# Embedding sums over a stream: eight chunks with their weights in one load, five slots, no folding on GpSimd

## The chip, the cores and the metric

The kernel runs on one core of a Trainium2 chip. The metric is the time of one execution on the device, in microseconds. The kernel before was run three times: 149.44, 149.46 and 149.66 us, median 149.46.

## What is computed

Five matrices of zeros and ones (int32, 512 rows; 12, 7500, 32, 12500 and 2500 columns) are each multiplied by a float32 table of 64 factors per column, and most results are divided by the row's number of ones:

```python
decades = d @ W_dec
decades = _norm_rows(decades, jnp.sum(d, axis=1))
movies = m @ W_mov
decades = _norm_rows(decades, jnp.sum(m, axis=1))
categories = _norm_rows(c @ W_cat, jnp.sum(c, axis=1))
persons = _norm_rows(p @ W_per, jnp.sum(p, axis=1))
companies = _norm_rows(q @ W_com, jnp.sum(q, axis=1))
return jnp.concatenate([decades, movies, categories, persons, companies], axis=1)
```

`_norm_rows` divides a row by its sum where that is not zero. Movies are not divided; the decades are divided twice, the second time by the movies' sums, so the last result needs the sum over all movie columns.

## The kernel before, in words

The index matrices lie in memory transposed. A **chunk** is 128 index columns: a tile of 128 partitions x 512 rows of the batch (int32), with 128 x 64 weights. TensorE multiplies a chunk as two halves of 256 batch rows (`multiply`, L377; one matmul shows as two records). Each chunk goes through three engines: ACT casts int32 to float32 (L252), TensorE multiplies into PSUM, and DVE adds the integers of the chunk to a running sum for the row sums (L287), four chunks in one instruction.

The work comes in **groups** of four chunks in a ring of four slots: 24 groups of persons, 4 of companies, 14 of movies. SP loads a group with two DMAs (`load`): 128 KB of weights into `w_ring` (L158), then 1 MB of indices into `idx_ring` (L163). Before it reloads a slot it waits until TensorE has multiplied (`products`) and DVE has added (`summed`) what was there (`wait_slot`, L168 to L174). The loops over rounds of four slots are hardware loops on SP, ACT, DVE and TensorE.

What does not fill a group is loose: six whole chunks (`idx_head`, 1.5 MB), and the rests of 84 persons, 68 companies and 76 movies with the 12 decades and 32 categories in ten small loads (L180, L181), issued after the first four groups. ACT casts them (L259, L261), GpSimd adds head chunks and rests into `head_sum` (L217 to L224). DVE adds the four groups of the first round, and then, before any other add, it stands in `finish("category")` until TensorE has done the category and decade sums:

```python
for s in range(SLOTS):
    add_group("person", 0, s, opens=(s == 0))
finish("category", 0)
```

`finish` is four DVE instructions in a row, each waiting for the one before: is_zero (L300), divisor (L301), reciprocal (L302), product (L305). When a matrix is complete, GpSimd folds its running sum from 2048 to 512 columns (L238), TensorE sums it over the partitions with a matmul by ones, and DVE finishes it. Persons are finished behind the company adds and companies behind the first late movie add. The last six groups of movies go to a sum of 1024 columns, `late` (L340 to L362), and the last two groups are loaded in pieces of two chunks and of one (L192). At the very end TensorE sums `late` (L387), DVE inverts it and scales the decades (L305), and SP stores that last result (L197).

## Time and profile before

| what | value |
|---|---|
| runs, median (lowest to highest) | 149.46 us (149.44 to 149.66) |
| profiled execution: span from first to last instruction | 149.0 us |
| median less that span | 0.46 us |
| DVE busy | 112.7 us, 76% |
| TensorE matmuls busy | 100.5 us, 67% |
| ACT busy | 91.2 us, 61% |
| GpSimd busy | 31.9 us, 21% |
| bytes by DMA, mean rate | 52.68 MB, 354 GB/s |
| mean granted TensorE clock | 0.937 of full speed |

All times below are in microseconds from the first instruction of one profiled execution. Busy time is the union of an engine's instructions. A share of the DMA engines near 1 means that all 16 had packets all the time. The profiled execution is known by its span alone; what lies around it is taken as the difference to the median of the runs.

### The profile page before, as it was taken

How to read it: one execution, taken by the hardware profiler on the slowest of the kernel's cores; microseconds unless marked ns; L12 is line 12 of the kernel's file. 1: busy time of each engine (PE TensorE's matmuls, PEld its weight loads, DVE VectorE, ACT ScalarE, POOL GpSimd, SP SyncE). 2: the span in 40 equal slices, each digit the busy share in tenths (PEclk: the TensorE clock that was granted, in tenths of full speed). 3: DMA queues.
4: the chain of work that ended last, by engine and by line, in shares of the span. 5: the costliest groups of instructions: out<-in, count | busy, mean ns of one | idle time of the engine just before them, and what ended most of it. 6: DMA issues, size and time to landing. Idle time of an engine off the chain costs nothing.

```text
span 149.0 us, 2416 instructions
## 1 busy us (share of the span) xinstructions
PE 100.5 (67%) x820; PEld 55.1 (37%) x820; DVE 112.7 (76%) x69; ACT 91.2 (61%) x94; POOL 31.9 (21%) x21
## 2 busy tenths in 40 slices
PE   0098502999736556675776679589987499667771
PEld 0064201755322223232332335357733244354331
DVE  0356600089999999768877888998999677999992
ACT  3375507976555756657757766775677466757640
POOL 5000000199995000000000009208100002900000
PEclk9999985558999999999999999999999959999997
DMA  4999999992889999999999999999989999998821
GB/s 119 418 418 376 239 295 415 416 391 95 288 352 407 345 416 398 414 419 413 408 415 413 410 409 419 406 418 405 413 299 342 408 424 421 397 410 290 269 75 54
DMA packets 14329, 52.68 MB, mean 354 GB/s; under 512 B 1892, under 2 KB 8036, under 8 KB 9076
## 3 DMA queue, kind: packets, MB, share of 16 engines
q1 hardware_dynamic: 14180, 52.47, 91.3%
q10 hardware_dynamic: 144, 0.13, 0.3%
q8 instruction: 4, 0.07, 0.2%
q14 instruction: 1, 0.01, 0.0%
HBM read 51.94 MB, written 0.66 MB: 353 GB/s over the span
## 4 chain that ended last, share of the span: by engine, by line
DMA 36%; DVE 29%; PE 15%; SPq 10%; issue 5%; ACT 4%; DVEq 0%; ACTq 0%
DMA idx_ring<-x_stream 30%; DVE running_person L287 14%; DMA w_short_sb<-w_short_category 6%; DVE late L348 5%; PE emb_ps_person L377 4%; ACT idxf_ring L252 4%; PE emb_ps_movie L377 3%; SPq L180 3%; SPq L158 3%; SPq L181 3%; PE emb_ps_company L377 2%; DVE inverse L302 2%; DVE late L340 2%; DVE late L354 2%; SPq L163 1%
## 5 line engine op out<-in xcount | busy, mean ns | idle before, releaser
L252 ACT CAST idxf_ring<-idx_ring 128x1024 f32<-128x1024 int32 x80 | 79.7, 1043 | 43.5 <-DMA idx_ring<-x_stream 42.3
L377 PE MATMUL emb_ps_person<-idxf_ring,w_ring 128*64 128x256 f32 x384 | 51.5, 413 | 26.8 <-ACT idxf_ring L252 26.8
L287 DVE TENSOR_TENSOR running_person<-running_person,idx_ring 128x2048 f32<-128x2048 f32 x23 | 55.9, 2430 | 9.3 <-DMA idx_ring<-x_stream 9.0
L377 PEld LDWEIGHTS emb_ps_person<-idxf_ring,w_ring 128*64 128x64 f32 x384 | 26.0, 145 | 51.5 <-ACT idxf_ring L252 32.4
L377 PE MATMUL emb_ps_movie<-idxf_ring,w_ring 128*64 128x256 f32 x224 | 29.1, 403 | 8.5 <-ACT idxf_ring L252 7.4
L377 PEld LDWEIGHTS emb_ps_movie<-idxf_ring,w_ring 128*64 128x64 f32 x224 | 15.1, 141 | 22.0 <-ACT idxf_ring L252 9.4
L287 DVE TENSOR_TENSOR running_movie<-running_movie,idx_ring 128x2048 f32<-128x2048 f32 x8 | 18.7, 2339 | 2.8 <-DMA idx_ring<-x_stream 2.4
L238 POOL TENSOR_TENSOR running_person<-running_person 128x1024 f32<-128x1024 f32 (+1 forms) x2 | 4.5, 2248 | 42.8 <-DVE running_person L287 42.7
L300 DVE TENSOR_SCALAR is_zero<-category_ps 128x256 f32<-128x256 f32 x1 | 0.4, 424 | 12.7 <-PE decade_ps L387 12.7
L377 PE MATMUL emb_ps_company<-idxf_ring,w_ring 128*64 128x256 f32 x64 | 7.7, 383 | 2.1 <-ACT idxf_ring L252 2.1
L238 POOL TENSOR_TENSOR running_movie<-running_movie 128x1024 f32<-128x1024 f32 (+1 forms) x2 | 4.5, 2245 | 20.9 <-DVE running_movie L287 20.8
L287 DVE TENSOR_TENSOR running_company<-running_company,idx_ring 128x2048 f32<-128x2048 f32 x3 | 7.8, 2585 | 0.3
L348 DVE TENSOR_TENSOR late<-late,idx_ring 128x1024 f32<-128x1024 f32 x6 | 7.4, 1226 | 0.3
L377 PEld LDWEIGHTS emb_ps_company<-idxf_ring,w_ring 128*64 128x64 f32 x64 | 4.4, 136 | 5.3 <-issue 3.4
L217 POOL COPY head_sum_person<-idxf_head 128x512 f32<-128x512 f32 x1 | 0.6, 612 | 26.4 <-ACT idxf_head L261 26.4
L259 ACT CAST idxf_short<-idx_short 84x512 f32<-84x512 int32 (+4 forms) x5 | 2.7, 613 | 5.4 <-DMA idx_short<-x_short_category 5.4
L283 DVE CAST running_person<-idx_ring 128x2048 f32<-128x2048 int32 x1 | 1.2, 1227 | 6.1 <-DMA idx_ring<-x_stream 6.1
L377 PE MATMUL category_ps<-idxf_short,w_short_sb 32*64 32x256 f32 x4 | 1.1, 649 | 7.0 <-issue 7.0
L302 DVE RECIPROCAL inverse<-divisor 128x256 f32<-128x256 f32 x3 | 5.3, 1753 | 0.1
L270 ACT CAST idxf_ring<-idx_ring 128x512 f32<-128x512 int32 (+1 forms) x6 | 4.5, 762 | 1.4 <-DMA idx_ring<-x_stream 1.4
L238 POOL TENSOR_TENSOR running_company<-running_company 128x1024 f32<-128x1024 f32 (+1 forms) x2 | 3.6, 1819 | 7.2 <-DVE running_company L287 7.1
L261 ACT CAST idxf_head<-idx_head 128x3072 f32<-128x3072 int32 x1 | 2.8, 2752 | 1.2 <-DMA idx_head<-x_head 1.2
(68 smaller groups left out, 60.7 us busy)
## 6 DMA issues: line engine op xcount, KB each, us to landing
idx_ring<-x_stream SPq DMA_DIRECT2D x40, 1024.0 KB, 7.5
w_ring<-w_stream SPq DMA_DIRECT2D x42, 128.0 KB, 5.5
idx_head<-x_head SPq DMA_DIRECT2D x1, 1536.0 KB, 11.7
idx_ring<-x_stream SPq DMA_DIRECT2D x2, 512.0 KB, 7.6
idx_ring<-x_stream SPq DMA_DIRECT2D x4, 256.0 KB, 5.7
w_head_sb<-w_head SPq DMA_DIRECT2D x1, 192.0 KB, 8.7
idx_short<-x_short_person SPq DMA_DIRECT2D x1, 168.0 KB
idx_short<-x_short_movie SPq DMA_DIRECT2D x1, 152.0 KB
```

The lines of the kernel that those rows point to most:

```text
L158: sp.dma_start(w_ring[:, s, :], w_stream[bass.ds(g, 1)].rearrange("o p w -> (o p) w")).then_inc(w_loaded[s], 16)
L180: sp.dma_start(idx_short[0:rows, i, :], x_short[name]).then_inc(idx_short_loaded, 16)
L181: sp.dma_start(w_short_sb[0:rows, i, :], w_short[name]).then_inc(w_short_loaded, 16)
L238: nc.gpsimd.tensor_tensor(r[:, 0:width], r[:, 0:width], r[:, width:2 * width], ALU.add).then_inc(folded, 1)
L252: nc.scalar.copy(idxf_ring[:, s, half], idx_ring[:, s, half]).then_inc(converted, 1)
L270: nc.scalar.copy(idxf_ring[:, s, columns], idx_ring[:, s, columns]).then_inc(piece_converted, 1)
L287: nc.vector.tensor_tensor(sums, sums, idx_ring[:, s, :], ALU.add).then_inc(summed, 1)
L302: then(nc.vector.reciprocal(out_tile, divisor[:, 0:columns]))
L340: nc.vector.tensor_tensor(late[:], idx_ring[:, s, lower], idx_ring[:, s, upper], ALU.add).then_inc(late_summed, 1)
L348: nc.vector.tensor_tensor(late[:], late[:], idx_ring[:, s, half], ALU.add).then_inc(late_summed, 1)
L354: nc.vector.tensor_tensor(late[:], late[:], idx_ring[:, s, columns], ALU.add).then_inc(late_summed, 1)
L377: last = nc.tensor.matmul(ps[h * FACTORS:(h + 1) * FACTORS, :], weights, idx[:, h * HALF:(h + 1) * HALF], start=start, stop=stop)
```

## The change

A piece of memory now holds, for each of 128 partitions, the indices of its chunks and behind them their weights, and is loaded by one DMA. The ring has five slots of eight chunks (2.36 MB, rows of 18 KB). Two head pieces of four chunks come first, into tiles of their own. The rests, decades and categories are packed by partition into two chunks (`mixed`: A holds 84 persons, 12 decades, 32 categories; B 68 companies and 60 movies) and one short one (C, 16 movies), loaded behind the first head piece. ACT casts two chunks at a time into a ring of eight units, `floats`. All loops are written out by Python lists: `PIECES` (loads), `UNITS` (casts and matmuls), `ADDS` (DVE's adds; each adds a run of chunks of one matrix). `FINISH_AFTER` and `SUM_AFTER` place the divisions and the row-sum matmuls. GpSimd only sets constants and clears the sums; the row sums of 2048 columns go to TensorE as they are. The last three slots are loaded as pieces of 6, 2, 4, 4, 2, 2, 1 and 1 chunks.

```diff
...
+A_DECADE, A_CATEGORY = REST["person"], P - ROWS["category"]
+B_MOVIE = REST["company"]
+C_ROWS = REST["movie"] - (P - REST["company"])
...
+SLOT_CHUNKS = 8
+SLOTS = 5
+UNIT = 2
+FLOAT_UNITS = 8
 GROUP = 4
-SLOTS = 4
-GX = GROUP * BATCH
-GW = GROUP * FACTORS
-HALF_GROUPS = (slice(0, GX // 2), slice(GX // 2, GX))
...
+HEAD = [Piece(run_of(("person", 4)), "head_0"), Piece(run_of(("person", 1), ("company", 3)), "head_1")]
+RING = [[run_of(("person", 8))] for _ in range(11)]
+RING += [[run_of(("person", 4), ("company", 4))], [run_of(("company", 8))], [run_of(("company", 4), ("movie", 4))]]
+RING += [[run_of(("movie", 8))] for _ in range(4)]
+LATE_FROM = len(RING)
+RING += [[run_of(("movie", n)) for n in slot] for slot in ((6, 2), (4, 4), (2, 2, 1, 1))]
...
+        if _at == 0:
+            BEFORE_SLOT[len(PIECES)] = _i - SLOTS
...
+UNITS = []
+for _i, _p in enumerate(PIECES):
+    UNITS += [(_i, c, min(UNIT, _p.n - c)) for c in range(0, _p.n, UNIT)]
+    if _i == MIXED_AFTER:
+        UNITS += [("AB", 0, 2), ("C", 0, 1)]
...
+    while _c < _p.n:
+        _name = _p.chunks[_c]
+        _n = min(2 if _late else GROUP, _p.chunks[_c:].count(_name))
+        _col = BATCH if _late and _i == N_PIECES - 1 else 0
+        ADDS.append((_i, "late" if _late else _name, _c, _n, _col))
+        _c += _n
...
+SUM_AFTER = {"person": units_until("person") + 4, "company": units_until("company") + 4,
+             "movie": UNITS_TO[max(a[0] for a in ADDS if a[1] == "movie")] + 2}
+FINISH_AFTER = {"category": 4, "person": adds_until("person") + 4, "company": adds_until("company") + 4}
...
+        ring = sb("ring", [P, SLOTS, SLOT_CHUNKS * CHUNK], I32)
+        heads = [sb(f"head_{i}", [P, p.words], I32) for i, p in enumerate(HEAD)]
+        mixed = sb("mixed", [P, 2 * BATCH + 4 * FACTORS], I32)
+        short = sb("short", [C_ROWS, CHUNK], I32)
+        floats = sb("floats", [P, FLOAT_UNITS, UNIT * BATCH])
...
-            def load_w(g, s):
-                sp.dma_start(w_ring[:, s, :], w_stream[bass.ds(g, 1)].rearrange("o p w -> (o p) w")
-                             ).then_inc(w_loaded[s], 16)
-
-            def load(g, s):
-                load_w(g, s)
-                sp.dma_start(idx_ring[:, s, :], x_stream[bass.ds(g, 1)].rearrange("o p x -> (o p) x")
-                             ).then_inc(idx_loaded[s], 16)
...
-            for s in range(SLOTS):
-                load(s, s)
-            for name, rows in SHORT.items():
-                i = SHORT_AT[name]
-                sp.dma_start(idx_short[0:rows, i, :], x_short[name]).then_inc(idx_short_loaded, 16)
-                sp.dma_start(w_short_sb[0:rows, i, :], w_short[name]).then_inc(w_short_loaded, 16)
-            sp.dma_start(w_head_sb[:], w_head).then_inc(w_head_loaded, 16)
-            sp.dma_start(idx_head[:], x_head).then_inc(idx_head_loaded, 16)
...
-            for i, (s, columns) in enumerate(TAIL_PIECES + LAST_PIECES):
-                if columns.start == 0:
-                    wait_slot(ROUNDS * SLOTS + s)
-                    load_w(ROUNDS * SLOTS + s, s)
-                sp.dma_start(idx_ring[:, s, columns], x_stream[ROUNDS * SLOTS + s, :, columns]
-                             ).then_inc(piece_loaded[i], 16)
...
+            def load(i):
+                sp.dma_start(tile_of(i), x_pieces[i]).then_inc(loaded[i], 16)
+
+            for i in range(N_PIECES):
+                before = BEFORE_SLOT.get(i, -1)
+                if before >= 0:
+                    emptied = max(k for k, p in enumerate(PIECES) if p.home == "ring" and p.slot == before)
+                    sp.wait_ge(products, UNITS_TO[emptied])
+                    sp.wait_ge(summed, ADDS_TO[emptied])
+                load(i)
+                if i == MIXED_AFTER:
+                    sp.dma_start(mixed[:], x_mixed).then_inc(mixed_loaded, 16)
+                    sp.dma_start(short[:], x_short).then_inc(short_loaded, 16)
...
-            for name, (_, extra, rest) in PLAN.items():
-                chunks = [idxf_head[:, h * BATCH:(h + 1) * BATCH]
-                          for h in range(HEAD_AT[name], HEAD_AT[name] + extra)]
-                total = head_sum[name]
...
-            for name, groups in (("person", COMPANY_ROUND * SLOTS), ("company", MOVIE_ROUND * SLOTS),
...
-                while width > BATCH:
-                    width //= 2
-                    r = running[name]
-                    nc.gpsimd.tensor_tensor(r[:, 0:width], r[:, 0:width], r[:, width:2 * width],
-                                            ALU.add).then_inc(folded, 1)
...
+            for name in ("company", "movie", "late"):
+                nc.gpsimd.memset(running[name][:], 0.0).then_inc(cleared, 1)
...
-                for half in HALF_GROUPS:
-                    nc.scalar.copy(idxf_ring[:, s, half], idx_ring[:, s, half]).then_inc(converted, 1)
...
+            for u, (i, c, n) in enumerate(UNITS):
+                if u >= FLOAT_UNITS:
+                    act.wait_ge(products, u + 1 - FLOAT_UNITS)
...
-            for s in range(SLOTS):
-                add_group("person", 0, s, opens=(s == 0))
...
-            with dve.Fori(1, PERSON_ROUNDS) as r:
-                for s in range(SLOTS):
-                    add_group("person", r, s)
-            for s in range(SLOTS):
-                add_group("company", COMPANY_ROUND, s, opens=(s == 0))
-            finish("person", 1)
-            dve.wait_ge(movie_sum_cleared, 1)
-            with dve.Fori(MOVIE_ROUND, LATE_ROUND) as r:
-                for s in range(SLOTS):
-                    add_group("movie", r, s)
...
+            for k, (i, name, c, n, col) in enumerate(ADDS):
+                dve.wait_ge(loaded[i], 16)
+                total = running[name][:, col:col + n * BATCH]
+                if k == 0:
+                    nc.vector.tensor_copy(total, indices(i, c, n)).then_inc(summed, 1)
+                else:
+                    if name in ("company", "movie", "late"):
+                        dve.wait_ge(cleared, 1 + ("company", "movie", "late").index(name))
+
+                    dve.wait_ge(summed, k)
+                    nc.vector.tensor_tensor(total, total, indices(i, c, n), ALU.add).then_inc(summed, 1)
+                if k + 1 == FINISH_AFTER["category"]:
+                    finish("category", 1)
+                    invert(decade_sum_ps)
+                    then(nc.vector.tensor_tensor(decade_mean[:], decade_emb_ps, by_factor(inverse[:, 0:QUARTERS]),
+                                                 ALU.mult))
+                if k + 1 == FINISH_AFTER["person"]:
+                    finish("person", 2)
+                if k + 1 == FINISH_AFTER["company"]:
+                    finish("company", 3)
...
+            def sum_rows(name):
+
+                pe.wait_ge(summed, adds_until(name))
...
                 for c in range(GROUP):
+                    last = multiply(sum_ps[name], ones[:], running[name][:, c * BATCH:(c + 1) * BATCH],
+                                    stop=(c == GROUP - 1))
+                last.then_inc(row_sums, 1)
...
+                    if u == len(UNITS) - 1:
+
+                        pe.wait_ge(summed, len(ADDS) - 1)
+                        sum_by_quarter(movie_sum_ps, running["late"][:, 0:BATCH], ones[:, 0:1])
...
+            pe.wait_ge(summed, len(ADDS))
+            sum_by_quarter(movie_sum_ps, running["late"][:, BATCH:2 * BATCH], ones[:, 0:1], closes=True
+                           ).then_inc(row_sums, 1)
```

How the instructions move, at three places.

**SP's queue, at the start.** Before, the last of the first four groups and the loose ends behind it (two loads of head chunks follow):

```order
L158 DMA w_ring<-w_stream 128x256
L163 DMA idx_ring<-x_stream 128x2048
L180 DMA idx_short<-x_short_person 84x512
L181 DMA w_short_sb<-w_short_person 84x64
L180 DMA idx_short<-x_short_company 68x512
L181 DMA w_short_sb<-w_short_company 68x64
L180 DMA idx_short<-x_short_movie 76x512
L181 DMA w_short_sb<-w_short_movie 76x64
L180 DMA idx_short<-x_short_decade 12x512
L181 DMA w_short_sb<-w_short_decade 12x64
L180 DMA idx_short<-x_short_category 32x512
L181 DMA w_short_sb<-w_short_category 32x64
```

and the queue's first rows now (`x_piece` is indices with weights):

```order
L196 DMA head<-x_piece 128x2304
L206 DMA mixed<-x_mixed 128x1280
L207 DMA short<-x_short 16x576
L196 DMA head<-x_piece 128x2304
L196 DMA ring<-x_piece 128x4608 x18
```

The ten loads of loose ends, of 12 to 84 partitions and with their weights apart, have become two behind the first piece, the head chunks come in pieces of their own, and the ring's slots follow at once.

**DVE, its last third.** Before, from the first late movie add:

```order
L340 TENSOR_TENSOR late<-idx_ring 128x1024
L300 TENSOR_SCALAR is_zero<-sum_ps_company 128x256
L301 TENSOR_TENSOR divisor<-sum_ps_company,is_zero 128x256
L302 RECIPROCAL inverse<-divisor 128x256
L305 TENSOR_TENSOR result_company<-emb_ps_company,inverse 128x256
L348 TENSOR_TENSOR late<-late,idx_ring 128x1024 x6
L354 TENSOR_TENSOR late<-late,idx_ring 128x1024 x2
L362 TENSOR_TENSOR late<-late,idx_ring 128x512 x4
```

and now, from the last company adds on (`ring` is a ring slot, `running_late` the late sum):

```order
L284 TENSOR_TENSOR running_company<-running_company,ring 128x2048 x4
L259 TENSOR_SCALAR is_zero<-sum_ps_person 128x256
L260 TENSOR_TENSOR divisor<-sum_ps_person,is_zero 128x256
L261 RECIPROCAL inverse<-divisor 128x256
L266 TENSOR_TENSOR result_person<-emb_ps_person,inverse 128x256
L284 TENSOR_TENSOR running_movie<-running_movie,ring 128x2048 x4
L259 TENSOR_SCALAR is_zero<-sum_ps_company 128x256
L260 TENSOR_TENSOR divisor<-sum_ps_company,is_zero 128x256
L261 RECIPROCAL inverse<-divisor 128x256
L266 TENSOR_TENSOR result_company<-emb_ps_company,inverse 128x256
L284 TENSOR_TENSOR running_movie<-running_movie,ring 128x2048 x5
L284 TENSOR_TENSOR running_late<-running_late,ring 128x1024 x10
L284 TENSOR_TENSOR running_late<-running_late,ring 128x512 x2
```

The person division stands behind four company adds as before; the company division, which stood among the late adds, stands behind four movie adds, with 17 adds still behind it; the head chunks' adds are DVE's now.

**TensorE, at the end.** Before, from the company sums:

```order
L377 MATMUL sum_ps_company<-running_company,ones 64x256 x2
L377 MATMUL emb_ps_movie<-idxf_ring,w_ring 64x256 x16
L387 MATMUL movie_sum_ps<-ones,running_movie 64x1 x8
L377 MATMUL emb_ps_movie<-idxf_ring,w_ring 64x256 x32
L387 MATMUL movie_sum_ps<-ones,late 64x1 x16
```

and now, from the last movie groups:

```order
L306 MATMUL emb_ps_movie<-floats,ring 64x256 x64
L318 MATMUL movie_sum_ps<-ones,running_movie 64x1 x32
L306 MATMUL emb_ps_movie<-floats,ring 64x256 x34
L318 MATMUL movie_sum_ps<-ones,running_late 64x1 x8
L306 MATMUL emb_ps_movie<-floats,ring 64x256 x2
L318 MATMUL movie_sum_ps<-ones,running_late 64x1 x8
```

The sum of the running movies takes 32 small matmuls where 8 stood, and the sum of the late ones is split: half of it stands ahead of the last unit's matmuls, half behind.

## Rows read from the trace of the kernel before

**Rows 1.** The page, parts 1 and 2: busy time; granted clock and GB/s in 40 slices.
```profile
PE 100.5 (67%) x820; PEld 55.1 (37%) x820; DVE 112.7 (76%) x69; ACT 91.2 (61%) x94; POOL 31.9 (21%) x21
...
PEclk9999985558999999999999999999999959999997
...
GB/s 119 418 418 376 239 295 415 416 391 95 288 352 407 345 416 398 414 419 413 408 415 413 410 409 419 406 418 405 413 299 342 408 424 421 397 410 290 269 75 54
```

**Rows 2.** Stretches: busy us of each engine, granted clock, DMA share, GB/s.
```profile
core 0: us, PE busy (x) PEld busy (x) DVE busy (x) ACT busy (x) POOL busy (x), PEclk, DMA share, GB/s
14.00:22.00 8.00, 2.96 (x26) 1.50 (x24) 2.46 (x2) 1.99 (x2) 0.00 (x0) 0.93 1.00 258
18.50:25.00 6.50, 0.00 (x0) 0.00 (x0) 0.00 (x0) 2.64 (x5) 0.00 (x0) 0.69 0.99 337
20.00:30.00 10.00, 4.81 (x32) 3.54 (x32) 0.00 (x0) 6.27 (x7) 0.86 (x2) 0.55 1.01 388
34.00:38.00 4.00, 4.00 (x32) 1.92 (x28) 3.97 (x3) 2.51 (x4) 3.92 (x3) 0.93 0.22 87
64.00:104.00 40.00, 30.46 (x266) 16.41 (x263) 34.41 (x17) 27.89 (x28) 7.30 (x4) 1.00 1.02 413
134.00:142.00 8.00, 6.10 (x54) 3.37 (x52) 7.51 (x7) 5.83 (x8) 0.00 (x0) 1.00 0.83 277
```

**Rows 3.** The chain that ended last, in order: start us, us, what.
```profile
13.54 9.00 DMA w_short_sb<-w_short_category
...
30.00 0.43 DVE is_zero L300
...
34.15 2.28 DVE running_person L287
...
67.91 7.61 DMA idx_ring<-x_stream
...
129.10 0.35 DVE is_zero L300
...
132.18 1.23 DVE late L348
...
144.55 1.26 PE movie_sum_ps L387 x32
```

**Rows 4.** DMA packets of two stretches, 4 to 12 us and 64 to 104 us.
```profile
DMA packets 848, 3.41 MB, mean 426 GB/s; under 512 B 96, under 2 KB 480, under 8 KB 480
...
DMA packets 4021, 16.51 MB, mean 413 GB/s; under 512 B 446, under 2 KB 2230, under 8 KB 2230
```

**Rows 5.** The page, part 3: fetches of instructions: packets, MB, share.
```profile
q8 instruction: 4, 0.07, 0.2%
```

**Rows 6.** Timeline of the first microseconds: start us, us, engine, line, operation.
```profile
0.75 0.39 SPq L158 DMA_DIRECT2D w_ring<-w_stream  x1
...
1.20 0.42 SPq L163 DMA_DIRECT2D idx_ring<-x_stream  x1
...
6.13 1.99 ACT L252 CAST idxf_ring<-idx_ring 128x1024 f32<-128x1024 int32 x2 [4.10 <-DMA idx_ring<-x_stream]
```

**Rows 7.** DVE's adds: line 287 by itself, and groups of instructions by shape.
```profile
L287 DVE TENSOR_TENSOR running_person<-running_person,idx_ring x23: 2291/2293/3249, 9.0 to 87.1; 128x2048 f32<-128x2048 f32 x23
...
L348 DVE TENSOR_TENSOR late<-late,idx_ring 128x1024 f32<-128x1024 f32 x6 | 7.4, 1226 | 0.3
...
L362 DVE TENSOR_TENSOR late<-late,idx_ring 128x512 f32<-128x512 f32 x4 | 2.5, 687 | 0.1
```

**Rows 8.** Timeline at full clock (67 to 70 us) and at half clock.
```profile
67.00 1.99 ACT L252 CAST idxf_ring<-idx_ring 128x1024 f32<-128x1024 int32 x2 [0.94 <-DMA idx_ring<-x_stream]
...
68.10 2.03 PE L377 MATMUL emb_ps_person<-idxf_ring,w_ring 128*64 128x256 f32 x16 [0.90 <-ACT idxf_ring L252]
...
30.76 0.24 PEld L377 LDWEIGHTS emb_ps_person<-idxf_ring,w_ring 128*64 128x64 f32 x2 [0.19 <-issue]
31.18 0.24 PEld L377 LDWEIGHTS emb_ps_person<-idxf_ring,w_ring 128*64 128x64 f32 x2 [0.19 <-issue]
```

More of the change, by code:

```diff
@@ L34 @@
 FACTORS = 64
-GROUP = 4
-SLOTS = 4
-GX = GROUP * BATCH
-GW = GROUP * FACTORS
-HALF_GROUPS = (slice(0, GX // 2), slice(GX // 2, GX))
-STREAMED = {"person": 12500, "company": 2500, "movie": 7500}
-SMALL = {"decade": 12, "category": 32}
-OUT_ORDER = ["decade", "movie", "category", "person", "company"]
-def split_rows(rows):
-    chunks, rest = divmod(rows, P)
-    return chunks // GROUP, chunks % GROUP, rest
-PLAN = {name: split_rows(rows) for name, rows in STREAMED.items()}
-N_GROUPS = sum(g for g, _, _ in PLAN.values())
@@ new lines @@
+ROWS = {"person": 12500, "company": 2500, "movie": 7500, "decade": 12, "category": 32}
+BIG = ("person", "company", "movie")
+OUT_ORDER = ["decade", "movie", "category", "person", "company"]
+WHOLE = {name: ROWS[name] // P for name in BIG}
+REST = {name: ROWS[name] % P for name in BIG}
+A_DECADE, A_CATEGORY = REST["person"], P - ROWS["category"]
+B_MOVIE = REST["company"]
+C_ROWS = REST["movie"] - (P - REST["company"])
+assert A_DECADE + ROWS["decade"] == A_CATEGORY and 0 < C_ROWS <= 32
+SLOT_CHUNKS = 8
@@ new lines, with n, words, run_of @@
+SLOTS = 5
+UNIT = 2
+FLOAT_UNITS = 8
+GROUP = 4
+@dataclass
+class Piece:
+    chunks: list
+    home: str
+    slot: int = 0
+    at: int = 0
+    @property
+    def n(self):
+        return len(self.chunks)
+    @property
+    def words(self):
+        return self.n * CHUNK
+def run_of(*parts):
+    return [name for name, n in parts for _ in range(n)]
+HEAD = [Piece(run_of(("person", 4)), "head_0"), Piece(run_of(("person", 1), ("company", 3)), "head_1")]
+RING = [[run_of(("person", 8))] for _ in range(11)]
@@ new lines @@
+assert {n: sum(p.chunks.count(n) for p in PIECES) for n in BIG} == WHOLE
+MIXED_AFTER = 0
+N_PIECES = len(PIECES)
+UNITS = []
[3 more added lines that the diff above has]
+        UNITS += [("AB", 0, 2), ("C", 0, 1)]
+FIRST_UNIT = {}
+UNITS_TO = {}
+for _u, (_i, _c, _n) in enumerate(UNITS):
+    FIRST_UNIT.setdefault(_i, _u)
+    UNITS_TO[_i] = _u + 1
+ADDS = []
+ADDS_TO = {}
+for _i, _p in enumerate(PIECES):
+    _late = _p.home == "ring" and _p.slot >= LATE_FROM
+    _c = 0
+    while _c < _p.n:
[4 more added lines that the diff above has]
+        _c += _n
+    ADDS_TO[_i] = len(ADDS)
@@ L431, in _ @@
-            multiply(emb_ps["category"], w_short_sb[0:rows, i, :], idxf_short[0:rows, i, :], start=True, stop=True)
-            multiply(sum_ps["category"], ones[0:rows, :], idxf_short[0:rows, i, :], start=True, stop=True)
-            i, rows = SHORT_AT["decade"], SMALL["decade"]
-            for j in range(QUARTERS):
-                nc.tensor.matmul(decade_emb_ps[:, j, :], idxf_short[0:rows, i, j * P:(j + 1) * P],
-                                 w_short_sb[0:rows, i, :], start=True, stop=True)
@@ new lines @@
+    rest = {name: (x[name][at[name]:], w[name][at[name]:]) for name in BIG}
+    b_movies = P - B_MOVIE
+    x_mixed = np.zeros((P, 2 * BATCH + 4 * FACTORS), np.int32)
+    blocks = [x_mixed[:, 2 * BATCH + k * FACTORS:2 * BATCH + (k + 1) * FACTORS] for k in range(4)]
+    x_mixed[0:A_DECADE, 0:BATCH], blocks[0][0:A_DECADE] = rest["person"]
+    x_mixed[A_DECADE:A_CATEGORY, 0:BATCH], blocks[1][A_DECADE:A_CATEGORY] = x["decade"], w["decade"]
+    x_mixed[A_CATEGORY:P, 0:BATCH], blocks[0][A_CATEGORY:P] = x["category"], w["category"]
```

382 lines of the change are left out of this document (140 added, 242 removed).

## The prediction

> **What bounds the kernel now.** I read the two summary parts of the page first. No engine is busy all the time (DVE 76%, TensorE 67%, ACT 61% of 149.0 us), and the line of GB/s is flat near 410 for most of the run with holes at the start, near a quarter of it, near three quarters, and at the end [rows 1]. So the kernel is a stream of loads with holes. The stretches then tell the flow from the holes [rows 2]: from 64 to 104 us the DMA engines are never free (share 1.02) at 413 GB/s, and there DVE works 34.4 of 40 us and TensorE 30.5. Between 14 and 22 us the same engines deliver 258 GB/s, between 34 and 38 us 87, between 134 and 142 us 277. The chain of waits names the causes [rows 3]. The ten small loads of loose ends end with one that lands 9 us after its issue, so ACT and TensorE come to the category sums late and DVE, which stands in front of them, begins its division only at 30.0 us; no ring slot is given back in that time, hence 87 GB/s. In the middle the chain is a load of 7.6 us, a cast, matmuls, and the next load. At the end it is DVE without a gap: the company division, then the last sums, so DVE and not the last load ends the run. The 174 whole chunks and the loose ends are some 52.0 MB; at 413 GB/s they are 126 us; some 23 us of 149 are holes, start and tail.
>
> **The change, term by term.** Time zero is the start of the span.
>
> *First landing.* The first big load was issued at 1.20 us and ACT began at 6.13 us, 4.93 us later [rows 6]. Now a load of the same 1.18 MB goes out first, where the small weights' load went (0.75 us, 0.45 earlier): about 5.6 us, between 5.2 and 6.1.
>
> *Stream.* A chunk with its weights is 128 x 576 x 4 = 0.295 MB. Rows of 18 KB in one load replace rows of 8 KB and 1 KB in two, so packets per byte fall to a quarter. No such load is in the trace. Mixed rows ran at 413 GB/s over 40 us and at 426 from 4 to 12 us [rows 4]; the ten microseconds that hold the 12 KB rows of the old head gave 388 [rows 2]. I take 424, near the upper end, since fewer packets speak for it, and keep 388 and 426 as ends. The ring is then refilled without holes. A slot holds 2.36 MB, 5.57 us of stream, and four others are queued behind it; a slot is empty some 5.5 us after landing (four casts of 1.0 us, matmuls one cast behind [rows 8]) or when DVE has added it, and either may be late by 16 us before a load waits. This cover hides the whole pack of loose ends too: ten loads become 0.69 MB in two loads (1.6 us of stream), their five casts become two, and TensorE's few extra matmuls (the sums are now 8 matmuls of 256 columns where POOL's folding left 2) lie in its spare 25%. Were the cover gone, each such piece would cost its own 1 to 3 us, as in [rows 3]. POOL's folding goes, and with it the slow adds: DVE's add of four chunks takes 2.29 us at the least and at the median, up to 3.25 [rows 7]; I use 2.29 for all.
>
> *Code.* The loops are written out: the order has 456 matmuls on TensorE where 250 stood. Four fetches of 16 KB each were seen [rows 5]; in proportion there will be 7. Each puts 16 KB on one DMA engine, which at 424/16 GB/s is 0.62 us; a piece has landed only when its slowest engine has. If all fetches hit one engine, 4 of them before the point used below cost 2.5 us, if none matters 0. I take 0.3 each, 1.2 us. The Trainium skill (Runtime: NRT & Kernel Launch, "Instruction fetch mechanics") says that an engine streams its code by its own DMA queue in 16 KB blocks and that this is mostly hidden, while taken branches can stall it. The block size agrees with the four packets here; by that rule this term is 0 and the sum below 1.2 us less.
>
> *DVE, the term that decides.* It now adds the six head chunks too, and its divisions stay. A slot of eight chunks lands every 5.57 us and costs two adds of 2.29 plus some 0.045 of waiting, 4.67 us: it gains 0.9 us per slot. The category division and the decade's (from 30.0 to 34.15 in the chain [rows 3], 4.2 us) come after its fourth add, in ring slot 0, and that delay is gone by slot 5. But the person division now stands behind the first add of slot 13 and the company one behind the first add of slot 15, each 3.1 us (from 129.10 to 132.18 in the chain [rows 3]), and after slot 17 adds are of two chunks, 1.23 us each [rows 7], no cheaper per chunk. Up to slot 13 DVE waits for data, so I count from there.
> Slot 13 lands at 5.6 + (116 chunks, 34.21 MB, and 0.69 MB of loose ends) / 424 GB/s = 5.6 + 82.3, plus 1.2 for code: 89.1 us. From there DVE never waits: 10 adds of four chunks (23.35), two divisions (6.2), 10 adds of two chunks at 1.29 with the wait (12.9), two of one chunk at 0.74 (1.5), together 44.0. Last add over at 133.1 us. The last load is in at 5.6 + 50.83 MB / 424 GB/s + 7 x 0.3 = 127.6 us; DVE trails it by about 5 us, so the small last loads buy little: what was DVE's trail before is DVE's trail again.
>
> *End.* From the last add's end (144.5) to the end of the span were 4.5 us, 1.26 of them 32 short matmuls [rows 3]. Now 16 come after it: 3.9 us. But TensorE is held by the wait ahead of its last unit for the add before the last (0.74 us earlier), and then has 16 short matmuls (0.63) and one chunk (0.5) to do: 0.4 more; and it has stood for some microseconds, so these may run at the lower clock: 0.3. Queued behind that wait is also the movie copy on ACT, which still ends sooner than the decade path. Tail 4.6.
>
> **Sum:** 89.1 + 44.0 + 4.6 = 137.7 us of span against 149.0. The median of the runs, 149.46, lies 0.46 above that span; I add it: **138.2 us**, 11.3 less. The saving is the holes of [rows 2] (87, 258 GB/s), not the tail.
>
> **Rivals.**
> 1. *The stream alone ends it.* If DVE does not trail (its adds or divisions cheaper than counted by 5 us), the end is the last landing + one add + 3.9: 127.6 + 0.74 + 3.9 + 0.46 = 132.7, from 130 (426 GB/s, no cost of code) to 136 (413). For it: DVE idles in every early slot. Against: each duration is taken from many equal adds, the minimum being the median.
> 2. *A slow stream.* Long rows at 388 GB/s as in the stretch of 20 to 30 us, or code fetches that all delay one engine, unchecked by a tight ring: slot 13 lands at 5.6 + 89.9 + 2.5 = 98.0, the end is 98.0 + 44.0 + 4.6 + 0.46 = 147; so 143 to 149. Against: that stretch also holds part of the idle time of the old ring.
> 3. *TensorE at half clock: slower than before.* Loads of eight chunks make longer bursts and longer pauses. The granted clock fell to half, 1.2 of 2.4 GHz, while TensorE stood from 18.5 to 25 us [rows 2] and once near 120 us [rows 1]. At half clock a pair of its matmul records takes 0.43 us [rows 8], so a chunk 0.86, more than the 0.70 that it takes to land; 174 chunks are 150 us, with the sums, the packed chunks, the start and the tail about 174. At full clock they are 88 (2.03 per four chunks [rows 8]). The end passes 149.8 when over some 58% of its work runs at half clock. Against: within 64 to 104 us it pauses in every group (30.5 of 40 us busy) and keeps 1.00 [rows 2]; the new pauses, about 1.5 us after 4.1 us of work, are in the same proportion. The Trainium skill (TensorE: Matmul & The Clock Gate, "HAM oscillation — how this bites in real kernels") warns of just this, short bursts with waits for DMA between them losing the full rate again and again; the trace so far shows it only for far longer or rarer pauses.
>
> **How the numbers follow.** My forecast 0.80, rival 1 0.08, rival 2 0.07, rival 3 0.03, something unnamed 0.02. Within the forecast, 426 GB/s with code free and a first landing at 5.2 give 5.2 + 81.9 + 44.0 + 4.6 + 0.46 = 136.2; 413 GB/s with all fetches on one engine give 5.6 + 84.5 + 2.5 + 49.1 = 141.7, and 400 GB/s with the middle cost of code 143.2. Downward the range reaches into rival 1. Range **134 to 143**: it leaves out half of rival 1, rivals 2 and 3 and the edge of my own. Less than 0.2%, 0.3 us, could not be told from no change. Faster 0.95 (forecast, rivals 1 and 2), same 0.01 (half of the unnamed), slower 0.04 (rival 3 and the other half of the unnamed).
>
> **What would show it.** Right: GB/s flat above 413 from 3 to about 125 us with no hole; loose ends' sums done before 13 us; DVE waiting for data in slots 6 to 13 and then without a gap to its last add, some 5 us behind the last landing; clock 1.00 through the middle; SP waiting for nobody until the last slots. Wrong if DVE waits for a load shortly before its last add (rival 1), if slots land more than 6 us apart (rival 2), if TensorE is the last to empty slots (rival 3), or if the division of persons or companies waits for row sums.

## The result, and the profile after

140.73 us median (140.06 to 141.05, four runs) against 149.56 of the kernel before on the same chip: ratio 0.939, 95% interval 0.935 to 0.943, faster. The profiled execution, the fastest of the four, took 140.06 us with a span of 138.3; the other spans were 138.8, 139.0 and 139.2. Predicted: 138.2 of time, 137.7 of span.

The page, parts 1 to 3 (40 slices of 3.46 us), beside [rows 1] and [rows 5]:

```profile
PE 104.5 (76%) x912; PEld 59.0 (43%) x912; DVE 110.5 (80%) x71; ACT 87.9 (64%) x92; POOL 5.0 (4%) x13
...
PEclk9999655899999999999999999999999999959995
...
GB/s 128 412 429 427 427 431 427 427 432 432 426 432 432 432 432 437 437 415 437 432 432 424 427 421 418 427 427 427 421 432 427 415 421 412 414 399 174 0 0 76
...
q8 instruction: 7, 0.11, 0.3%
```

The holes of [rows 1] are gone: the line is flat from the second slice until the loads end, and then empty, while the program goes on. Stretches of the same execution (columns as in [rows 2]):

```profile
core 0: us, PE busy (x) PEld busy (x) DVE busy (x) ACT busy (x) POOL busy (x), PEclk, DMA share, GB/s
...
15.00:26.00 11.00, 11.00 (x82) 7.04 (x80) 9.59 (x11) 7.00 (x8) 0.00 (x0) 0.53 1.01 427
26.00:121.00 95.00, 74.80 (x676) 40.16 (x674) 84.53 (x44) 68.53 (x71) 0.00 (x0) 1.00 1.00 426
...
125.00:134.00 9.00, 5.61 (x66) 3.67 (x64) 8.07 (x8) 2.10 (x4) 0.00 (x0) 1.00 0.12 43
134.00:138.30 4.30, 1.11 (x23) 0.91 (x19) 1.03 (x5) 0.37 (x1) 0.00 (x0) 0.57 0.18 61
```

After 125 us only 0.39 MB came in (9 us at 43 GB/s), so the last load was in near 126 us; DVE worked on until 134. Half clock from 15 to 26 us cost nothing: in e3 the clock was whole there (1.00) and slot 13 came no earlier (below).

DVE's timeline (start us, us, operation, in brackets the wait before it):

```profile
5.87 1.23 DVE L278 CAST running_person<-head 128x2048 f32<-128x2048 int32 x1 [5.87 <-DMA head<-x_piece]
...
44.90 4.69 DVE L284 TENSOR_TENSOR running_person<-running_person,ring 128x2048 f32<-128x2048 f32 x2 [0.67 <-DMA ring<-x_piece]
...
88.88 2.29 DVE L284 TENSOR_TENSOR running_company<-running_company,ring 128x2048 f32<-128x2048 f32 x1 [0.79 <-DMA ring<-x_piece]
91.09 0.42 DVE L259 TENSOR_SCALAR is_zero<-sum_ps_person 128x256 f32<-128x256 f32 x1
...
94.24 9.57 DVE L284 TENSOR_TENSOR running_movie<-running_movie,ring 128x2048 f32<-128x2048 f32 x4
...
106.88 11.99 DVE L284 TENSOR_TENSOR running_movie<-running_movie,ring 128x2048 f32<-128x2048 f32 x5
119.00 15.11 DVE L284 TENSOR_TENSOR running_late<-running_late,ring 128x1024 f32<-128x1024 f32 x12
135.15 0.16 DVE L259 TENSOR_SCALAR is_zero<-movie_sum_ps 128x4 f32<-128x4 f32 x1 [1.04 <-PE movie_sum_ps L318]
```

From 44.90 to 88.88 eight slots land 5.50 us apart (2.359 MB each, 429 GB/s) and DVE waits for each; slot 13 lands at 88.88. From there it never waits for data, until the last add ends at 134.11. The additions at line 284 (minimum, median, maximum) are now all alike, where [rows 7] had 3249 ns:

```profile
L284 DVE TENSOR_TENSOR running_person<-running_person,ring x23: 2291/2292/2293, 16.0 to 77.9; 128x2048 f32<-128x2048 f32 x23
```

What stands between two such adds is in the chain of waits (start us, us, what): between two of persons, between two of movies, between two late ones.

```profile
24.76 0.03 issue
24.81 0.04 issue
24.86 2.30 DVE running_person L284
...
111.73 2.30 DVE running_movie L284
114.06 0.05 DVEq L283
114.11 0.04 issue
114.15 2.30 DVE running_movie L284
...
119.00 1.24 DVE running_late L284
120.27 0.05 DVEq L283
120.31 0.04 issue
120.36 1.23 DVE running_late L284
```

A person add has two waits in the code (piece loaded, add before it), a movie or late add a third (the sum cleared): pitch 2.39 against 2.425, and 1.36 for two chunks. Before, every second late add had one, as the load of its slot was already waited for, and the pitch alternated between 1.25 and 1.33.

ACT's timeline shows one more thing, early:

```profile
16.03 3.89 ACT L241 CAST floats<-ring 128x1024 f32<-128x1024 int32 x4 [3.51 <-DMA ring<-x_piece]
22.88 3.89 ACT L241 CAST floats<-ring 128x1024 f32<-128x1024 int32 x4 [2.96 <-DMA ring<-x_piece]
28.36 3.90 ACT L241 CAST floats<-ring 128x1024 f32<-128x1024 int32 x4 [1.59 <-DMA ring<-x_piece]
```

The second slot comes 6.85 us after the first, the third 5.48 later: some 1.3 us are lost once.

### The profile page after: what moved, and what is told of

The parts are those of the page before. It is cut to its first block, busy times and chain, and to the rows that moved or that the text cites. A ratio compares the mean times of both kernels' runs of the same rounds, so it can differ in the third digit from the quotient of the medians.

```text
span 138.3 us, 2181 instructions
## 1 busy us (share of the span) xinstructions
PE 104.5 (76%) x912; PEld 59.0 (43%) x912; DVE 110.5 (80%) x71; ACT 87.9 (64%) x92; POOL 5.0 (4%) x13
## 4 chain that ended last, share of the span: by engine, by line
DVE 47%; DMA 42%; PE 4%; issue 2%; SPq 1%; ACT 1%; DVEq 1%; ACTq 0%
DMA ring<-x_piece 42%; DVE running_movie L284 15%; DVE running_person L284 13%; DVE running_late L284 9%; DVE inverse L261 4%; PE emb_ps_person L306 3%; DVE running_company L284 2%; DVE divisor L260 1%; DVE is_zero L259 1%; PE movie_sum_ps L318 1%; ACT floats L241 1%; DVEq L283 1%; SPq L196 1%; PE emb_ps_movie L306 0%; DVE result_person L266 0%
## 5 line engine op out<-in xcount | busy, mean ns | idle before, releaser
L241 ACT CAST floats<-ring 128x1024 f32<-128x1024 int32 (+1 forms) x84 | 80.8, 1032 | 33.8 <-DMA ring<-x_piece 32.0
L284 DVE TENSOR_TENSOR running_person<-running_person,ring 128x2048 f32<-128x2048 f32 x23 | 52.7, 2292 | 10.2 <-DMA ring<-x_piece 8.9
L306 PE MATMUL emb_ps_person<-floats,ring 128*64 128x256 f32 x368 | 45.1, 396 | 12.9 <-ACT floats L241 12.9
L306 PEld LDWEIGHTS emb_ps_person<-floats,ring 128*64 128x64 f32 x368 | 23.9, 140 | 34.3 <-ACT floats L241 24.9
L306 PE MATMUL emb_ps_movie<-floats,ring 128*64 128x256 f32 x232 | 29.6, 405 | 5.0 <-ACT floats L241 4.9
L306 PEld LDWEIGHTS emb_ps_movie<-floats,ring 128*64 128x64 f32 x232 | 15.7, 143 | 17.7 <-ACT floats L241 11.4
L284 DVE TENSOR_TENSOR running_movie<-running_movie,ring 128x2048 f32<-128x2048 f32 x9 | 20.6, 2292 | 1.0
L284 DVE TENSOR_TENSOR running_late<-running_late,ring 128x1024 f32<-128x1024 f32 (+1 forms) x12 | 13.6, 1137 | 1.6
L284 DVE TENSOR_TENSOR running_company<-running_company,ring 128x2048 f32<-128x2048 f32 x4 | 9.2, 2293 | 1.8 <-DMA ring<-x_piece 1.6
L306 PE MATMUL emb_ps_company<-floats,ring 128*64 128x256 f32 x64 | 8.0, 389 | 1.6 <-ACT floats L241 1.6
```

Source lines behind the costliest of these rows:

```text
L241: nc.scalar.copy(unit_floats(u)[:, 0:n * BATCH], indices(i, c, n)).then_inc(converted, 1)
L284: nc.vector.tensor_tensor(total, total, indices(i, c, n), ALU.add).then_inc(summed, 1)
L306: last = nc.tensor.matmul(ps[h * FACTORS:(h + 1) * FACTORS, :], w, idx[:, h * HALF:(h + 1) * HALF], start=start, stop=stop)
```

## The experiments

Two theories. **A:** the stream has no holes left, DVE from slot 13 on sets the end, and each part of the change closes a hole or shortens DVE's chain. **B:** what the chain shows is a symptom, and something else takes the time (the end, many inputs, the clock). Kernels run against the changed one unless said otherwise; "last add" is its end in the profiled execution (134.11 in the changed kernel).

**e1: companies first**, so that one division falls where DVE still waits for data.

```diff
-RING = [[run_of(("person", 8))] for _ in range(11)]
-RING += [[run_of(("person", 4), ("company", 4))], [run_of(("company", 8))], [run_of(("company", 4), ("movie", 4))]]
+RING = [[run_of(("company", 8))] for _ in range(2)]
+RING += [[run_of(("person", 8))] for _ in range(11)]
+RING += [[run_of(("person", 4), ("movie", 4))]]
...
```

> Companies are streamed first (ring slots 0 and 1), persons behind them, movies last; the same chunks, adds and divisions. Theory 'DVE's chain from slot 13 on is the end': the company division (3.1 us) leaves that chain and falls where DVE waits for data anyway, so the last add ends 3.1 us sooner (134.1 to about 131.0) and the span falls from 138.3 to about 135.2; slot 13 lands as before (88.9). Rival 'the last landing and TensorE behind it set the end': no change, within 0.5 us.

139.64 us (139.49 to 139.83), ratio to before 0.932 (0.926 to 0.938); profiled span 137.7. DVE's timeline:

```profile
99.90 2.29 DVE L285 TENSOR_TENSOR running_movie<-running_movie,ring 128x2048 f32<-128x2048 f32 x1 [0.78 <-DMA ring<-x_piece]
...
117.39 15.10 DVE L285 TENSOR_TENSOR running_late<-running_late,ring 128x1024 f32<-128x1024 f32 x12
134.57 0.16 DVE L260 TENSOR_SCALAR is_zero<-movie_sum_ps 128x4 f32<-128x4 f32 x1 [2.08 <-PE movie_sum_ps L319]
```

The last add ends at 132.49, 1.6 earlier and not 3.1: without the division at slot 13 DVE waits for slots 14 and 15 too, so the chain without waits begins at 99.90. Moving work off a chain gains only what the stream allows. And 1.0 of it goes again in a longer wait at the end (2.08 for 1.04), which e9 takes up.

**e3: one input tensor** for all the pieces, against the thought that many inputs make the longer time around the span.

```diff
-                sp.dma_start(tile_of(i), x_pieces[i]).then_inc(loaded[i], 16)
+                at = sum(PIECES[k].words for k in range(i)) * P
+                piece = x_pieces[at:at + P * PIECES[i].words].rearrange("(p x) -> p x", p=P)
+                sp.dma_start(tile_of(i), piece).then_inc(loaded[i], 16)
...
```

> The 28 pieces lie one behind the other in one input tensor instead of 28; nothing else. The changed kernel's time is 1.8 us above its span, that of the kernel before 0.5 above. Theory 'the many inputs cost what lies around the span': the span stays near 138.3 to 139.2, the time less the span falls from 1.8 to about 0.5, so the time falls by about 1.3 us. Rival 'the longer program or its semaphores cost it': the time less the span stays at 1.8.

141.10 us (140.84 to 141.19), span 139.2, so 1.9 around it as ever: that thought falls. Slot 13 landed at 88.80.

**e10: the kernel before, once more**, unchanged, for its own span.

> The kernel before, unchanged, for its time and its span in one and the same execution. Theory 'what lies around the span was misread': time less span is 1.7 to 2.2 us as in all other runs, not 0.5, so the span of an execution of 149.5 us is about 147.6. Rival 'the changed kernel's longer program or its more inputs lie around the span': 0.5 us here.

149.58 us, span 147.6: 2.0 around it. So an execution with a span of 149.0 is a longer one than those behind the median of 149.46.

**e4: no falling sizes**, the last 22 chunks as pieces of 8, 8 and 6.

```diff
-RING += [[run_of(("movie", n)) for n in slot] for slot in ((6, 2), (4, 4), (2, 2, 1, 1))]
+RING += [[run_of(("movie", n)) for n in slot] for slot in ((8,), (8,), (6,))]
...
```

> The last three slots are loaded as one piece each, of 8, 8 and 6 chunks, instead of 6, 2, 4, 4, 2, 2, 1 and 1. Theory 'DVE trails the stream': when the last load has landed (about 126.3) DVE still has about 12 chunks to add, so it never waits for the bigger pieces and the span stays within 0.4 us of 138.3. Rival 'the falling sizes shorten the tail': 2 to 4 us longer.

141.12 us, span 139.3. The late adds start at 119.02, and the last ends at 134.12: falling sizes buy nothing up to there, where DVE trails the loads by 8 us. The span is 1.0 longer through the wait at the end (2.08), but not in the way of e3: the last unit now holds two chunks, so eight records instead of four stand between the two halves of the late sum (1.51 us busy for 0.66), and the clock is 1.00 from 131 to 134 and 0.59 from 134 to 136.5. The single chunk at the end may be worth a part of that microsecond; this run does not share it out.

**e9: TensorE kept at work** while it waits for the add before the last, with ten matmuls of no use into a bank that is already read.

```diff
+                        for _ in range(5):
+                            multiply(emb_ps["category"], ones[:], idx[:, 0:BATCH], start=True, stop=True)
                         pe.wait_ge(summed, len(ADDS) - 1)
```

> The changed kernel with ten extra matmuls (about 2.5 us at full clock, into a bank that is no longer used) on TensorE in the 3.4 us in which it stands before the last sums. Theory 'the end costs one microsecond more when the clock has fallen to half while TensorE stands': DVE waits 1.0 us for the last 16 sums, as in the profiled run of the changed kernel and not 2.1 as in three of the four runs of the first set; span 138.2 to 138.5. Rival 'the last sums are slow for another reason': 2.1 us and a span of 139 or more.

140.24 us, span 138.4. Stretches at the end, of e3 and then of e9:

```profile
131.00:134.00 3.00, 0.66 (x13) 0.69 (x14) 2.60 (x4) 0.00 (x0) 0.00 (x0) 0.67 0.00 0
134.00:137.00 3.00, 2.07 (x28) 1.66 (x26) 0.81 (x5) 0.37 (x1) 0.00 (x0) 0.50 0.11 39
```

```profile
131.00:134.00 3.00, 3.00 (x38) 2.06 (x36) 2.60 (x4) 0.00 (x0) 0.00 (x0) 1.00 0.00 0
134.00:137.00 3.00, 1.23 (x32) 0.99 (x30) 1.11 (x5) 0.37 (x1) 0.00 (x0) 1.00 0.13 44
```

In e3 TensorE has stood for several microseconds, the granted clock is down to 0.50, and the same last matmuls keep it busy 2.07 of 3 us; in e9 it has worked on, the clock is 1.00, and DVE's wait is 1.09 instead of 2.09. e9 is one execution, though, and the changed kernel's profiled one had the short wait too (1.04), after a pause as long as e3's, with the clock at 1.00 until 134. So what the runs tie to the length of the wait is the clock beside the last matmuls; that the ten extra ones hold it up is not shown by a single run. The last path is up to a microsecond longer when the clock has fallen: 2.08 in e1 and e2 too, 1.66 in e12 and 1.28 in e8, where it falls while these matmuls run. The changed kernel's other runs, 0.5 to 0.9 longer, would fit the long path, but have no trace.

**e2: rows of 8 KB and 1 KB** instead of 18 KB, four loads to a slot.

```diff
-                sp.dma_start(tile_of(i), x_pieces[i]).then_inc(loaded[i], 16)
+                for a, b in parts(i):
+                    sp.dma_start(tile_of(i)[:, a:b], x_pieces[i][:, a:b]).then_inc(loaded[i], 16)
...
```

> Each piece is loaded by a pair of DMAs for each four chunks, rows of 8 KB of indices and 1 KB of weights, as the kernel before had them; slots, order and engines stay. Theory 'long rows in one load carry the stream faster': the stream falls from about 421 to 427 GB/s to about 413, slot 13 lands 2 to 3 us later (about 91.4) and so does the last add; span about 141. Rival 'row length does not matter, only that the ring has no holes': span unchanged within 0.5 us.

144.59 us, span 142.8. The page:

```profile
GB/s 126 399 405 421 418 398 411 417 413 409 411 410 418 407 410 418 411 407 410 418 415 406 408 416 408 408 409 413 417 406 407 415 398 406 408 387 255 0 0 73
```

Some 410 where 428 stood: slot 13 lands at 92.32, 3.4 later, and all of it reaches the last add (137.55). The old rate of [rows 4], 413, was that of this way of loading, not of the memory. Whether the shorter rows cost it or the four loads in place of one, this run does not separate.

**e12: the packed chunks in ten small loads**, all else kept.

```diff
-                    sp.dma_start(mixed[:], x_mixed).then_inc(mixed_loaded, 16)
+                    for a, b, col in ((0, 84, 0), (0, 68, BATCH), (68, P, BATCH), (84, 96, 0), (96, P, 0)):
+                        w_col = 2 * BATCH + (2 if col else 0) * FACTORS
+                        sp.dma_start(mixed[a:b, col:col + BATCH], x_mixed[a:b, col:col + BATCH]
+                                     ).then_inc(mixed_loaded, 16)
...
```

> The changed kernel with the packed chunks A and B loaded by ten small DMAs of 84, 68, 60, 12 and 32 partitions (indices and weights apart) instead of one of 128. Theory 'a load of few partitions runs on few DMA engines and delays these': the packed chunks land at 10 us or later instead of 7.6, and as nothing holds the engines together the later landings stay late by 1 to 3 us; slot 13 at 90 to 92, span 139.5 to 142. Rival 'the deep ring hides the small loads': slot 13 within 0.5 us of 88.9, span 138.3 to 139.3.

143.88 us, span 142.1. Two stretches of e12, then the same of the changed kernel:

```profile
3.00:7.00 4.00, 0.00 (x0) 0.00 (x0) 0.86 (x1) 0.86 (x1) 2.67 (x3) 1.00 0.97 343
7.00:10.00 3.00, 2.76 (x14) 1.63 (x16) 0.37 (x1) 1.13 (x2) 0.00 (x0) 1.00 1.04 252
```

```profile
3.00:7.00 4.00, 0.03 (x2) 0.03 (x2) 1.13 (x1) 1.13 (x2) 2.66 (x3) 1.00 1.00 414
7.00:10.00 3.00, 3.00 (x14) 1.68 (x16) 0.10 (x1) 2.33 (x3) 0.00 (x0) 1.00 1.15 472
```

The DMA engines are busy all the time in both (share 0.97 and above), yet move 2.1 MB in these seven microseconds instead of 3.1. Slot 13 lands at 92.04, 3.2 later, and the last add ends 3.2 later. A deep ring does not hide this: the lost bytes are at the head of the same queue.

**e5: GpSimd folds again**, TensorE sums 512 columns.

```diff
...
+            for name in BIG:
+                pool.wait_ge(summed, adds_until(name))
+                width = GROUP * BATCH
+                while width > BATCH:
+                    width //= 2
+                    r = running[name]
+                    nc.gpsimd.tensor_tensor(r[:, 0:width], r[:, 0:width], r[:, width:2 * width],
+                                            ALU.add).then_inc(folded, 1)
...
```

> The changed kernel with the folding of the three running sums back on GpSimd (2048 to 512 columns) and the short sums on TensorE. Theory 'DVE's adds are slowed while GpSimd adds, and DVE is the end': the company and movie folds fall into DVE's chain behind slot 13, adds beside them take 3 us and more, the last add ends 3 to 6 us later, span 141 to 145. Rival 'the folds lie beside DVE at no cost': span 138.3 to 139.3.

145.13 us, span 143.3. GpSimd's and then DVE's timeline:

```profile
80.29 5.66 POOL L234 TENSOR_TENSOR running_person<-running_person 128x1024 f32<-128x1024 f32 x2 [74.61 <-DVE running_person L296]
...
121.43 5.63 POOL L234 TENSOR_TENSOR running_movie<-running_movie 128x1024 f32<-128x1024 f32 x2 [24.64 <-DVE running_movie L296]
```

```profile
80.34 12.60 DVE L296 TENSOR_TENSOR running_company<-running_company,ring 128x2048 f32<-128x2048 f32 x4
...
121.42 17.88 DVE L296 TENSOR_TENSOR running_late<-running_late,ring 128x1024 f32<-128x1024 f32 x12
```

While GpSimd folds, the same DVE adds stretch: four in 12.60 us instead of some 9.6, the late ones in 17.88 instead of 15.11. The last add ends at 139.30, 5.2 later: the largest single part, though GpSimd is never on the chain.

**e8: three slots** for five.

```diff
-SLOTS = 5
+SLOTS = 3
```

> The changed kernel with three slots of eight chunks instead of five. Theory 'two loads queued behind the one that lands are enough (11 us of stream against 5.5 to 9 us until a slot is empty), and DVE is the end': slots land as before, 5.5 us apart, but for the first, where DVE is 7 us late behind the category division; span 138.3 to 140. Rival 'the gain comes from the depth of five slots': holes in the stream again, span above 142.

142.60 us, span 140.8. The page:

```profile
GB/s 123 415 412 445 445 429 429 330 424 367 418 419 424 435 429 435 445 408 440 429 372 403 432 424 426 429 398 450 355 424 351 401 357 389 418 393 359 40 0 75
```

Dips to 330, 367, 372 and, late, 351 to 357 are back, and the span lies between the two that were expected; slot 13 lands at 91.16 (2.3 later), and the last add ends at 136.40. Depth is worth 2.3 us here, less than each of the three parts above.

**e6: the kernel before, with the category division behind the person adds**: is the division in front of DVE the cause of its hole at 34 us?

```diff
-            finish("category", 0)
-            invert(decade_inverse[:], decade_sum_ps)
-            scale(decade_mean[:], by_factor(decade_inverse[:]), decade_emb_ps).then_inc(decades_scaled, 1)
             with dve.Fori(1, PERSON_ROUNDS) as r:
                 for s in range(SLOTS):
                     add_group("person", r, s)
+            finish("category", 0)
...
```

> The kernel before, with the category division and the decades' mean moved on DVE from behind the first round to behind the last person round; nothing else. Theory 'the hole at 34 to 38 us is DVE standing in front of the category sums while four slots wait for it': the slots are given back when TensorE has done them, some 3 us sooner; the hole shrinks and the span falls to 145 to 147. Rival 'the small loads alone hold TensorE and with it the slots': less than 1 us gained.

148.81 us, span 146.7, 0.9 less than e10's; other executions of the kernel before had spans from 147.3 to 149.1. SP's queue and then DVE's timeline:

```profile
16.71 0.34 SPq L163 DMA_DIRECT2D idx_ring<-x_stream  x1
...
20.77 0.33 SPq L163 DMA_DIRECT2D idx_ring<-x_stream  x1
35.11 0.33 SPq L158 DMA_DIRECT2D w_ring<-w_stream  x1
```

```profile
30.19 2.61 DVE L287 TENSOR_TENSOR running_person<-running_person,idx_ring 128x2048 f32<-128x2048 f32 x1 [10.96 <-DMA idx_ring<-x_stream]
```

DVE, freed of the division, stands until 30.19 all the same, now for the fifth group: issued at 16.71 behind the small loads and the head chunks, it lands 13.5 us later. Until a group has come no slot comes free, and SP issues nothing from 21.1 to 35.1, in e10 until 36.27. The division stood in the chain of [rows 3] because it waited for small loads; by itself it held the ring for about 1 us, and the expectation of 3 falls. With e12 this points to the small loads as the first cause of both old holes. That the head chunks in the same queue have a share is not excluded, nor that TensorE has one: it works at half clock (0.50) from 30 to 34 us, and its products of the fifth group are the last thing that SP waits for before 35.1.

**e7: adds that do not depend on each other.** e1's order; each add of four chunks becomes two of two chunks into different columns, with one wait for each piece, each sum's clearing and the last add to the same columns. The person division and the sums for it come earlier, right behind slot 13.

```diff
-                    dve.wait_ge(summed, k)
+                    if add_needs(k):
+                        dve.wait_ge(summed, add_needs(k))
...
-                dve.wait_ge(loaded[i], 16)
+                if k == 0 or ADDS[k - 1][0] != i:
+                    dve.wait_ge(loaded[i], 16)
```

> The changed kernel with a shorter DVE chain: companies first in the stream; the person division right behind slot 13; each add of four chunks as two of two chunks on the two halves of the running sum, and of two as two of one, so that an add waits only for the add before the last; no repeated waits for a load or a clearing. Theory 'DVE's chain is the end': DVE catches up with the stream before the last load (some 126), the last add ends near 127.5 instead of 134.1, span 131 to 133, time 133 to 135. Rival 'TensorE or the stream are the next bound already now': the span stays above 136.

135.54 us (135.50 to 135.82), ratio 0.902 (0.897 to 0.907), span 134.0. DVE's timeline:

```profile
95.10 0.42 DVE L279 TENSOR_SCALAR is_zero<-sum_ps_person 128x256 f32<-128x256 f32 x1 [1.27 <-PE sum_ps_person L328]
...
98.27 18.26 DVE L306 TENSOR_TENSOR running_movie<-running_movie,ring 128x1024 f32<-128x1024 f32 x16
116.44 13.33 DVE L306 TENSOR_TENSOR running_late<-running_late,ring 128x512 f32<-128x512 f32 x22
```

Two chunks take 1.14 us where half a four-chunk pitch was 1.21, and a late chunk 0.61 where it was 0.68: an add, which lasts 1.22, starts before the one ahead of it has ended. The last add ends at 129.77, 4.3 earlier than in the changed kernel and 2.7 earlier than in e1; how much of that is the overlap, the waits saved or the earlier division, this run does not separate. It was expected at 127.5: for 1.27 of the missing 2.3 us the person division waits for TensorE, 0.33 in e11 with those sums a unit earlier.

**e11: the last chunk's row sums on TensorE**, straight from its cast; persons' sums one unit earlier.

```diff
...
+                    if u == len(UNITS) - 1:
+                        sum_by_quarter(movie_sum_ps, idx[:, 0:BATCH], ones[:, 0:1])
...
```

> The kernel of halves with two edits: TensorE's row sums of the persons one unit earlier (DVE waited 1.3 us for them), and the row sums of the very last chunk by TensorE from its own floats instead of by DVE. Theory 'DVE's chain is still the end, by some 3 us behind the last landing': 1 us from the earlier division and 0.6 to 0.9 from the last chunk; span 134.0 to about 132.2, time about 134. Rival 'what is left is the stream and a fixed tail': no change, within 0.4 us.

134.77 us (134.56 to 134.94), ratio 0.900 (0.896 to 0.904), span 132.8: the fastest here. Its chain is DMA 52%, TensorE 41%, DVE 1%: DVE's last add (128.06) no longer ends anything. A slot that lands at 114.91 is the last load in the chain; behind it stand one cast and then TensorE without a gap:

```profile
116.09 2.03 PE emb_ps_movie L328 x16
118.12 1.81 PE movie_sum_ps L340 x63
119.93 7.66 PE emb_ps_movie L328 x68
```

and so on until 129.6. So the stream sets the time up to there, and then TensorE's own work does, in which the row sums of the running movies alone take 1.81 us.

## Why the prediction was right, and where it was off

The mechanism held; three of its terms were mis-sized, one agreed by luck, and the cause of the old holes was only half read.

| term | predicted | measured |
|---|---|---|
| slot 13 lands | 89.1 | 88.88 |
| DVE from there to the last add | 44.0 | 45.2 |
| tail | 4.6 | 4.2 (5.2 in e3) |
| around the span | 0.46 | 1.76 |
| time | 138.2 | 140.06 in the profiled execution, median 140.73 |

- **Around the span (+1.3, the largest miss).** The step took the median of some runs less the span of another execution. Whenever both come from one execution the difference is 1.7 to 2.1 (1.76 here, 1.86 in e3, 1.98 in e10). Span against span the change took 147.6 (e10) to 138.3 or 139.2, 8.4 to 9.3, where 11.3 was forecast.
- **DVE's chain (+1.2).** The step priced the adds at 2.335 and 1.29. The trace of before had the pitch of 2.42, in five movie adds in a row that take 11.97 us; and counting the waits in the code would have shown that late adds now have three each. Measured: 2.425 and 1.36, so adds 23.98, late adds 15.11, divisions 6.14. DVE trails the last load by 8 us, not 5.
- **Tail.** The 0.3 for a lower clock is 1.0 when it happens (e3). The 3.9 that the step starts from is right by luck. At 144.5 the third of the last four adds ended; the four take 2.50 us from 142.60, so the last one ended at 145.10, 3.9 before the end of the span, and 16 matmuls came behind it then too.
- **Stream.** 429 GB/s between slots for 424; first landing 5.87 for 5.6. Code: there were seven fetches, as forecast. What can be put down to them is one late slot of some 1.3, where the sum has 1.2 as 0.3 for each of four; that the two agree is luck. In this kernel, e1, e3, e4, e7 and e11 the slot that is in transit at the first fetch comes after 6.8 to 7.0 us, whichever it is, and later fetches move nothing; in e12 not even the first does. That the fetch is the cause is argued, as no run leaves it out. The rule of the Trainium skill (Runtime: NRT & Kernel Launch, "Instruction fetch mechanics"), by which this term was 0, holds here for all fetches but, if that is right, the first.
- **Where the saving lies.** "The saving is the holes" holds: the GB/s line is flat. But "this cover hides the whole pack of loose ends too" was wrong: small loads cost 3.2 us under the same cover (e12); packing them is what helped. Put back alone, each part moves the last add: GpSimd's folding 5.2, four loads of short rows to a slot 3.4, small loads 3.2, three slots 2.3, big last loads 0.0. Together 14.1, more than the 9 gained, so before they probably hid partly behind each other; the runs do not share it out further.
- **Rivals.** The stream did not end it (rival 1). Without DVE's trail the time is within that rival's 130 to 136 (134.77 in e11), but there TensorE follows the stream for 13.5 us, which that rival does not have. The stream was not slow (rival 2). TensorE kept 1.00 from 26 to 121 us, busy 74.8 of 95, so rival 3's half clock came only at the edges; the warning of the Trainium skill (TensorE: Matmul & The Clock Gate, "HAM oscillation — how this bites in real kernels") did not come true through pauses of 1.5 us. The share of 58% in rival 3 is 61% by its own figures (24 of 62 us). SP, against the text, waited all along for DVE, harmlessly: the queue behind it was full. One more sign failed: the loose ends' sums were done at 14.7 us (categories) to 19.6 (movies) and not before 13, which cost nothing, as DVE came to them at 18.24.

## What to carry to other kernels

When holes in a stream are closed, the next bound is the engine that trails it: count its instructions from the last moment at which it waits for data, with the number of waits that the code puts in front of each, and look whether work can move ahead of that moment. A step in the chain that waits (the category division) may be a symptom; move it alone before giving it the credit. Take span and time from the same execution.

## What was not expected of the hardware

- A DMA share of 1 does not mean full rate: 252 GB/s with the engines never free in e12, 410 with four loads of 8 KB and 1 KB rows to a slot, 429 with one load of 18 KB rows.
- GpSimd's adds stretch DVE's: 12.60 us for four adds instead of 9.6 (e5).
- A third wait on a semaphore costs DVE some 0.03 us in front of an add (a pitch of 2.425 for 2.39); adds without dependence overlap by more than that (1.14 us a pair of chunks in e7, though one such add takes 1.22).
- TensorE's clock at the very end fell in some executions of the same instructions and not in others; what decides it is open.
